# First loads spread over two DMA queues, and a key bias row broadcast by DMA

## What was changed

The first piece of context is loaded in two halves. Before, ScalarE's queue carried both halves, the row `bk` (one partition, 2 KB) and `ident`, while SyncE's queue began with the four weight tiles of 256 KB. After, SyncE's queue begins with weight tile 0, the second context half, weight tiles 2 and 3, and carries `ident` after the second context piece; ScalarE's queue carries the first context half, weight tile 1, and `bk` written to all 128 partitions by one DMA (256 KB written). The product with a row of ones that spread `bk` over partitions (L869) and ScalarE's copy of it out of PSUM (L574) are gone; VectorE waits for the DMA instead. One product of ones is added in front (WARM 10 to 11), and of the three between the key products two now stand after the first half and one after the second (before: one and two).

```diff
--- before.py
+++ after.py
@@ -79,7 +79,7 @@
 NT = -(-HE // P)
 TAIL = HE - (NT - 1) * P
 TG = 4
-WARM = 10
+WARM = 11
 BESIDE = (3, 4, 5, 6)
 WHOLE_KEYS = ((0, 0), (0, 1), (1, 0), (1, 1), (2, 0), (2, 1), (3, 0))
 O1_PARTS = (slice(0, 1), slice(1, 2), slice(2, 4))
@@ -211,7 +211,6 @@
 
         at = area("area_q", 3 * FW // 2)
         q = at("q", 0, [NH * HD // 2])
-        bk_row = at("bk_row", 0, [NKV * HD])
         sq = at("q_sq", 1024, [NH * HD // 2])
         bq = at("bq", 2048, [NH * HD // 2])
         w3 = at("f_w_ternary", 0, [3, FW], BF16)
...
@@ -398,11 +397,12 @@
                 sp.dma_start(ctx_raw[:, j], a["ctxT"][:, j]).then_inc(ctx_in[j], 16)
 
             load_kv(0)
-            load_kv(1)
+            sp.dma_start(ctx_raw[:, 0, 1], a["ctxT"][:, 0, 1]).then_inc(ctx0_in[1], 16)
             load_kv(2)
             load_kv(3)
             load_ctx(1)
             load_ctx(2)
+            sp.dma_start(ident[:, :], a["ident"]).then_inc(id_in, 16)
             load_ctx(3)
             sp.dma_start(x[:, :], a["x"]).then_inc(x_in, 16)
             load_ctx(4)
@@ -560,18 +560,15 @@
                 act.copy(whi[:, c, cols], w_raw[:, c, cols]).then_inc(w_hi, 1)
 
 
-            for c in range(KC):
-                act.dma_start(ctx_raw[:, 0, c], a["ctxT"][:, 0, c]).then_inc(ctx0_in[c], 16)
-            act.dma_start(bk_row[:1, :], a["L0_bk"]).then_inc(bk_in, 16)
-            act.dma_start(ident[:, :], a["ident"]).then_inc(id_in, 16)
+            act.dma_start(ctx_raw[:, 0, 0], a["ctxT"][:, 0, 0]).then_inc(ctx0_in[0], 16)
+            act.dma_start(w_raw[:, 1, 0:NKV * HD], a["w_kv"][P:2 * P, 0:NKV * HD]).then_inc(wk_in[1], 16)
+            act.dma_start(bk[:, :], a["L0_bk"][0, :].partition_broadcast(P)).then_inc(bk_in, 16)
             weights_high(0)
             for c in range(KC):
                 act.wait_ge(ctx0_in[c], 16)
                 act.copy(chi[:, 0, c], ctx_raw[:, 0, c]).then_inc(c_hi, 1)
             weights_high(1)
             weights_high(2)
-            act.wait_ge(bk_spread, 1)
-            act.copy(bk[:CH, :], ps[4][:CH, :]).then_inc(bk_ready, 1)
             weights_high(3)
             ctx_high(1)
 
@@ -863,12 +860,8 @@
                                            start=kc == 0 and m == 0, stop=kc == KC - 1 and m == 2)
                             if kc == KC - 1 and m == 2:
                                 mm.then_inc((k_done, v_done)[kv], 1)
-                    if kv == 0 and kc == 0:
-                        keep_clock(1, 7, ones[:, :])
-                        pe.wait_ge(bk_in, 16)
-                        pe.matmul(ps[4][:CH, :], ones[:1, :CH], bk_row[:1, :], start=True, stop=True).then_inc(bk_spread, 1)
-                    elif kv == 0:
-                        keep_clock(2, 7, ones[:, :])
+                    if kv == 0:
+                        keep_clock(KC - kc, 7, ones[:, :])
             for c in range(2, NC):
                 project(0, c)
                 if c >= SLOTS:
@@ -1311,7 +1304,7 @@
                 dve.tensor_tensor(ktok[:CH, c % SLOTS, :], ps[c % 2][:CH, :], bk[:CH, :], ALU.add).then_inc(k_biased, 1)
 
             weights_low(2)
-            dve.wait_ge(bk_ready, 1)
+            dve.wait_ge(bk_in, 16)
             bias_keys(0)
             weights_low(3)
             bias_keys(1)
```

More of the change, by code:

```diff
@@ L323, in flamingo_program @@
         (dve_chain, pool_chain, act_chain, mhalf_set, ones_set, oT_set, var_ready, rstd_ready, xn_ready, xt_done,
-         xt_copied, w_hi, w_lo, wl_split, c_hi, c_lo, bk_spread, bk_ready, k_done, v_done, k_biased, v_copied, k_squared, k_summed, kr_ready, k_scaled,
+         xt_copied, w_hi, w_lo, wl_split, c_hi, c_lo, k_done, v_done, k_biased, v_copied, k_squared, k_summed, kr_ready, k_scaled,
          kt_done, kt_hi, kt_lo) = (sem(n) for n in (
             "dve_chain", "pool_chain", "act_chain", "mhalf_set", "ones_set", "oT_set", "var_ready", "rstd_ready",
-            "xn_ready", "xT_done", "xT_copied", "w_hi", "w_lo", "w1kv_lo_ready", "ctx_hi", "ctx_lo", "bk_spread", "bk_ready", "k_done", "v_done", "k_biased",
+            "xn_ready", "xT_done", "xT_copied", "w_hi", "w_lo", "w1kv_lo_ready", "ctx_hi", "ctx_lo", "k_done", "v_done", "k_biased",
             "v_copied", "k_squared", "k_summed", "k_r_ready", "k_scaled", "kT_done", "kT_hi", "kT_lo"))
```

## What the kernel has to compute

```python
k = (encoder_hidden_states @ Wk + bk).reshape(b, se, NKV, HD).transpose(0, 2, 1, 3)
v = (encoder_hidden_states @ Wv + bv).reshape(b, se, NKV, HD).transpose(0, 2, 1, 3)
q = _rmsnorm(q, qn_w)
k = _rmsnorm(k, kn_w)
```

## Baseline

| | |
|---|---|
| time before, median of 2 runs | 177.33 us (177.01 to 177.64) |
| profiled execution, its own time | 177.46 us |
| span of its slowest core | 175.3 us (all cores 174.1 to 175.3) |
| TensorE busy | 170.6 us, 97% of the span |
| VectorE / ScalarE / GpSimd busy | 127.6 / 98.7 / 44.9 us |
| chain that ended last | PE 97%, DVE 1%, issue 1% |
| queue q1 (SyncE's) | 13866 packets, 26.46 MB |
| queue q10 (ScalarE's) | 504 packets, 0.35 MB |
| granted TensorE clock, all cores | 1.0 |

### One profiled run, no edit

How to read it: one execution, slowest core, us unless ns; L and a number is a source line. 1 busy time by engine, 2 the same in 40 slices (tenths; PEclk the granted TensorE clock), 3 DMA queues, 4 the chain that set the end, 5 groups by cost and what they waited for, 6 DMA issues and landing times.

```text
span 175.3 us, 4032 instructions; the slowest of 8 cores (174.1 to 175.3 us)
## 1 busy us (share of the span) xinstructions
PE 170.6 (97%) x1637; PEld 137.2 (78%) x1637; DVE 127.6 (73%) x346; ACT 98.7 (56%) x157; POOL 44.9 (26%) x48
## 2 busy tenths in 40 slices
PE   7999999999999999999999999999999999999994
PEld 7778877387877799898999987899998863336993
DVE  0386887969999996978899656775899667699000
ACT  3474457358984699796974515841698704202220
POOL 0006996828970072000400020001320002600000
DMA  6999999700000295796006999959500039996000
GB/s 159 204 290 336 301 358 243 166 2 2 0 4 0 39 254 189 162 294 204 0 4 161 257 295 285 262 174 210 120 4 4 4 99 295 278 274 227 0 4 13
DMA packets 14388, 27.06 MB, mean 154 GB/s; under 512 B 767, under 2 KB 11569, under 8 KB 13346
## 3 DMA queue, kind: packets, MB, share of 16 engines
q1 hardware_dynamic: 13866, 26.46, 54.0%
q10 hardware_dynamic: 504, 0.35, 0.9%
HBM read 26.75 MB, written 0.06 MB: 153 GB/s over the span
## 4 chain that ended last, share of the span: by engine, by line
PE 97%; DVE 1%; issue 1%; ACT 0%
PE psum L797 16%; PE psum L847 10%; PE psum L1230 6%; PE psum L929 6%; PE psum L918 6%; PE psum L997 5%; PE psum L1103 5%; PE psum L1013 5%; PE psum L1201 5%; PE psum L908 4%; PE psum L861 4%; PE psum L1117 3%; PE psum L809 3%; PE psum L779 3%; PE psum L947 2%; PE psum L1152 2%
## 5 line engine op out<-in xcount | busy, mean ns | idle before, releaser
L512 POOL TENSOR_TENSOR k_r<-k_var,minus_half 125x4 f32<-125x4 f32 x12 | 14.1, 1175 | 19.7 <-DVE k_var L1330 19.6
L847 PE MATMUL psum<-kT_hi_lo,qT_hi 128*112 128x500 f32 x48 | 16.5, 401 | 0.3 <-issue 0.2
L797 PE MATMUL psum<-w_hi,ctx_hi 128*125 128x512 f32 x40 | 16.7, 417 | 0.0
L1374 DVE CUSTOM_DVE_ANT_0 probs<-psum,mask 112x500 f32<-112x500 f32 x24 | 15.7, 673 | 0.4 <-issue 0.4
L797 PE MATMUL psum<-w_lo,ctx_hi 128*125 128x512 f32 x40 | 15.8, 394 | 0.0
L797 PE MATMUL psum<-w_hi,ctx_lo 128*125 128x512 f32 x40 | 15.7, 394 | 0.0
L608 ACT ACTIVATE k_sq<-k_tok 125x512 f32<-125x512 f32 x12 | 7.6, 633 | 12.9 <-DVE k_tok L1311 12.9
L640 ACT ACTIVATE probs<-probs,s_neg_max 112x1500 f32<-112x1500 f32 x8 | 12.4, 1548 | 3.7 <-DVE s_neg_max L1379 3.7
L527 POOL TENSOR_SCALAR f_w_raw<-f_w_raw,w_scale 128x2048 f32<-128x2048 f32 x3 | 6.7, 2232 | 28.9 <-DVE w_scale L1304 28.9
L929 PE MATMUL psum<-ident,probs 112*125 112x112 f32 x96 | 13.4, 273 | 0.0
L515 POOL TENSOR_TENSOR k_tok<-k_tok,k_r 125x512 f32<-125x512 f32 x12 | 12.9, 1073 | 0.9
(11 more groups left out here) (284 smaller groups left out, 448.9 us busy)
## 6 DMA issues: line engine op xcount, KB each, us to landing
e_w<-in_e_w SPq DMA_DIRECT2D x7, 1024.0 KB, 9.9
e_w<-in_e_w SPq DMA_DIRECT2D x4, 768.0 KB, 13.1
wq<-in_L_Wq SPq DMA_DIRECT2D x1, 2048.0 KB, 14.5
wo<-in_L_Wo SPq DMA_DIRECT2D x4, 512.0 KB, 7.3
e_b<-in_e_b SPq DMA_DIRECT2D x2, 748.0 KB, 8.4
ctx_raw<-in_ctxT SPq DMA_DIRECT2D x5, 250.0 KB, 8.6
w_raw<-in_w_kv SPq DMA_DIRECT2D x4, 256.0 KB, 5.9
f_w_raw<-in_w_gateT SPq DMA_DIRECT2D x1, 1024.0 KB, 17.5
```

Of the source, the lines that this page charges most:

```text
L512: pool.tensor_tensor(r, kvar[:, c % SLOTS, :], mhalf[:CH, 0:NKV], ALU.pow).then_inc(kr_ready, 1)
L797: mm = pe.matmul(ps[2 * kv + c % 2][:CH, :], t[:, c // PC, kc, c % PC * CH:(c % PC + 1) * CH], w[:, kc, kv * NKV * HD:(kv + 1) * NKV * HD] ...
L847: mm = pe.matmul(ps[m % 3][:TT, 0:SB], qq[:, 2 * u:2 * u + 2, :].rearrange("p h s -> p (h s)"), kT[:, u // 2, part, n * SB:(n + 1) * SB], ...
L1374: dve.tensor_tensor_reduce(out=probs[:TT, u % 4, n * SB:(n + 1) * SB], in0=ps[m % 3][:TT, 0:SB], in1=mask[:TT, n * SB:(n + 1) * SB], scale ...
```

## Timing with the edit

Run time went up by 1.3%.

The changed kernel takes 179.69 us (median of 11 runs, 178.11 to 181.04); the kernel before takes 177.34 us (10 runs, 176.79 to 177.64). The ratio is 1.0129, with a 95% interval of 1.0095 to 1.0163: slower by about 2.3 us, where 0.7 us less was forecast. The profiled execution took 179.64 us, its slowest core 177.6 us.

The account below looks back on a forecast made before the run. The prediction took the kernel as bound by TensorE from its first product on. It summed 177.33 - 1.05 (bias product) + 0.2 (added product) + up to 0.3 (late bias) to 176.5 to 176.8 us, said 176.6 us, range 175.9 to 177.6 us.

Parts of the forecast that it names:

- let the broadcast in at its bytes alone: Start-up loads: the bias broadcast counted as 256 KB ahead of the second context piece, expected just in time, up to 0.3 us lost.
- VectorE's order covers them: Second context piece: its low part, made at 12.35 us, was held by VectorE's order, not the load; that order moves up too.
- the allowance of 0.3 us: Second context piece behind the 256 KB of the bias: up to 0.3 us lost, added to the forecast time.
- the way to the other side: Start-up: the broadcast holds up the bias addition and second context piece by over a microsecond, or TensorE's clock falls; 178.3 us.
- the chain of products carries a start-up loss or gain to the end: Whole kernel: the chain of waits is one unbroken row of products, so start-up savings should reach the end one for one.
- The removed bias product: Start-up chain on TensorE: taking out the bias product removes 1.05 us.
- the forecast of 0.85 us: Start-up: 1.05 us saved by the bias product less 0.2 us for the added front product, if operands are in time.
- the forecast of 0.7 us: Whole kernel: 176.6 us forecast from 177.33 us, after the bias product, the added product and up to 0.3 us lost.
- The forecast that the second half starts near 8.2 us: Second half of the first context piece: high weights ready at about 8.1 us, start near 8.2 instead of 9.08 us.
- The other way to a loss: Before the second half: TensorE sits idle, its clock falls back, six products of 1.58 us take about twice that; 178.3 us.

## Looking back

### Why the prediction was wrong

**The main cause.** The broadcast reads one row of 2 KB of HBM 128 times on each of the 8 cores, and on one core of each pair of neighbours these reads are slow: 266 to 333 ns a packet in the mean instead of 84 to 87. They occupy the DMA engines that also carry the weight tiles of the values, so that core moves 141 GB/s between 6 and 9 us where its neighbour moves 284, casts its last weight tile at 11.9 us (9.1 to 9.9 us on the cores before), and starts late. The time is that of the slowest of 8 cores. Shown: with nothing changed but the source, 128 distinct rows in place of one, the kernel took 176.77 us against 177.26 us before (ratio 0.9972), where the change as made took 179.69 us against 177.34 us (ratio 1.0129). With 8 rows read 16 times each it took 176.92 us. With the broadcast alone and the loads as before it took 180.12 us; with the loads dealt out as in the change, but the bias spread by the product as before, it took 177.15 us, no difference.

**The step that failed** is the one that let the broadcast in at its bytes alone. The prediction counted 256 KB ahead of the second context piece, held that VectorE's order covers them, and allowed 0.3 us. For bytes that is about right, as the run with 128 rows shows: the same 256 KB in the same place leave a gain of 0.5 us. But on half the cores the broadcast did not run at the speed of its bytes: there chunk 2 started at 14.16 to 14.50 us, on the other four at 12.24 to 13.29 us, so the allowance of 0.3 us stood against more than 1 us. The prediction also looked at the wrong load behind it: the second context piece wasn't cast before 12.76 us either (10.12 us before on that core), but what the late core waited for first were the two value weight tiles (1.14 and 2.10 us). It named a broadcast that holds up the start by over a microsecond as the way to the other side, with 178.3 us, but outside its range, and it was still 1.4 us short.

**That the chain of products carries a start-up loss or gain to the end** held on six of the eight cores: from the start of the queries' product on they took 144.4 to 144.8 us, as all eight did before. It did not hold on the two slowest ones, which took 145.4 and 146.2 us. On the slowest the queries' product started 1.76 us later than on the same core before, and so did everything up to 135 us; more was lost behind that (see below).

**The removed bias product** did not give its whole time. The prediction read 1.05 us from the slowest core, whose second half started at 9.08 us; on the other cores of the same execution it started at 7.98 to 8.63 us. After the change it started at 7.20 to 8.37 us, and on the four undisturbed cores the chain up to it was now a load and the casts behind it. On core 3, the slowest before, the start came 0.94 us earlier; the six products then took 1.92 us instead of 1.58, as TensorE waited 0.43 us for the low weights from VectorE; and behind them one product of ones stood instead of two, which gave 0.22 us. That makes 0.82 us, which came near the forecast of 0.85 us by other terms than those in its sum, so the agreement is in part luck. On core 7 the bias product was over before the operands came; its chain before the change reads

```profile
1.19 5.80 DMA ctx_raw<-in_ctxT
...
7.00 0.40 ACT ctx_hi L570
7.40 0.53 ACT w_hi L560
7.93 0.04 issue
7.98 1.91 PE psum L861 x6
```

and removing the product could give that core nothing. Without the slow reads the gain was 0.5 us (ratio 0.9972, which leaves 0.2 to 0.8 us), so the forecast of 0.7 us is not ruled out. The forecast that the second half starts near 8.2 us fits the upper part of the 7.20 to 8.37 us measured. The other way to a loss that the prediction named, a fall of TensorE's clock before the second half, did not come: the granted clock of the stretch 0 to 13 us is 1.00 on all eight cores, the upper level of 2.4 GHz.

**A part that is only located, not explained.** Against itself before, the slowest core lost 1.76 us at the start and 3.5 us by the end. Against the core that was slowest before, it was 1.0 us late at the queries' product and 2.3 us at the end. So in the profiled execution more than half of the difference arises behind the start-up. It comes after 135 us, most of it inside the second output projection (before and after, core 7):

```profile
141.31 1.09 PE psum L1127 x16
142.40 0.86 PE psum L1163 x4
```

```profile
143.25 0.95 PE psum L1120 x13
144.20 1.29 issue
145.49 0.33 PE psum L1120 x2
```

TensorE stops for 1.29 us and waits for nothing that the profile shows, between two products of one unbroken run. In the two profiles with the one-row broadcast (the change as made and the broadcast alone) six cores began the queries' product at 31.45 us or later. On five of them the rest of the program took 145.3 to 146.2 us from there, on the sixth and on the eight cores before the change 144.4 to 144.8 us; four of the five stop at this same place, behind the thirteenth of the sixteen products, for 0.65 to 1.29 us. A late start alone does not bring the stop: with 16 rows read 8 times each, two cores began the queries' product at 31.57 and 32.66 us and took 144.5 and 144.7 us from there. Without the one-row broadcast no core of any profile stops there for more than 0.28 us. What sets the four apart is a packet of the instruction queue: it began at 142.84 to 143.07 us, 0.5 to 1.0 us after the first of the 32 products of this line (the chain shows the last sixteen), where on the other 52 cores of the seven profiles it had begun before that product or at most 0.02 us after it. That points to the supply of instructions; no run tested it.

**Pairs.** That the two cores of a pair disturb each other is read from the pattern, one late core in each pair, and not from a run with one core of a pair silent. The Trainium skill, "HBM Reference", section "Specifications (TRN2)", states that the two cores of a pair share one HBM domain and its bandwidth; the pattern agrees with the pairing. Bandwidth was not what ran out: between 6 and 9 us of their spans the late core and its neighbour moved 141 and 284 GB/s, while with 128 rows both cores of that pair moved 273 and 289 GB/s. Why only one core of the two pays stays open.

### What to carry to other kernels

A DMA that broadcasts one row of HBM to all partitions has a price that its bytes don't show: store the row several times (here 8 rows, read 16 times each, were enough) and look at the outer dimension of the copy (8 was slow here, 16 was not). Look at the spans of all cores after any change to loads, since the time is that of the slowest one and a pattern over cores (one in each pair) points to the kind of cause. Before counting a removed product as gain, look on every core whether it stood on the chain or inside a wait for a load.

### What the runs showed of the hardware

- 128 reads of one 2 KB row on each of the 8 cores: 84 to 87 ns a packet in the mean on one core of each pair, 266 to 333 ns on the other. On the fast core nearly every packet takes 84 ns, on the slow one they scatter from 81 to over 1000 ns; 128 distinct rows gave 90 to 112 ns in the mean everywhere, 8 rows 97 to 141 ns.
- Slow packets on one queue take the other queue with them: q1 moved 0.20 MB in 3 us beside the slow broadcast and 0.62 MB on the neighbour.
- The same 256 KB, written as 8 groups of 16 partitions instead of 16 groups of 8, were issued in 1052 to 1193 ns instead of 623 to 628 ns and landed so late that VectorE waited 0.8 to 2.7 us for them on all cores (at most 0.6 us with 16 groups).
